# A mixture of experts whose second product is turned around: split form, weights spread by DMA, a second GELU for the high part

**Trace summary.** One profiled execution on the slowest core, in us unless ns is written; L12 is line 12 of the kernel. 1 busy time (PEld: TensorE's weight loads), 2 busy tenths in 40 slices (PEclk: granted clock), 3 DMA queues, 4 the chain that ended last, 5 costly groups with the idle time before them and its releaser, 6 DMA issues. The chain is left out here.

```text
span 2544.9 us, 45412 instructions
## 1 busy us (share of the span) xinstructions
PE 2255.7 (89%) x13784; PEld 1596.9 (63%) x13784; DVE 1770.9 (70%) x4779; ACT 1386.0 (54%) x2519; POOL 441.3 (17%) x470
## 2 busy tenths in 40 slices
PE   5888787878998998899999999999998488888878
PEld 3444455543333333699989989899997355556647
DVE  4887888877888886656565655655556677777756
ACT  2444322225777777466555555655555366666654
POOL 1222134430000000110011000110000333333331
PEclk9999889888999999899999999999999699999989
DMA  3000000000000000200000010000000000000001
GB/s 84 0 0 0 1 0 0 0 0 1 1 1 0 1 0 1 67 0 0 16 18 0 0 34 1 0 0 1 0 0 0 17 18 18 22 17 22 21 5 33
DMA packets 22458, 25.58 MB, mean 10 GB/s; under 512 B 4017, under 2 KB 12862, under 8 KB 22334
## 3 DMA queue, kind: packets, MB, share of 16 engines
q1 hardware_dynamic: 18282, 20.78, 3.0%
q10 hardware_dynamic: 4052, 3.39, 0.5%
HBM read 13.67 MB, written 2.10 MB: 6 GB/s over the span
## 5 line engine op out<-in xcount | busy, mean ns | idle before, releaser
L1443 ACT ACTIVATE a_probs<-a_bank 128x512 f32<-128x512 f32 (+3 forms) x1024 | 480.2, 520 | 175.3 <-PE a_bank L1258 84.2
L1837 PE MATMUL moe_bank<-moe_w,moe_hT 128*128 128x128 f32 x4096 | 475.5, 276 | 0.0
L1837 PEld LDWEIGHTS moe_bank<-moe_w,moe_hT 128*128 128x128 f32 x4096 | 467.3, 192 | 2.5
L1889 ACT ACTIVATE moe_hT<-moe_bank,moe_b 128x512 f32<-128x512 f32 x512 | 349.6, 689 | 218.9 <-PE moe_bank L1828 215.4
L1640 DVE TENSOR_REDUCE a_maxima<-a_best_scores 128x2 f32<-128x1024 f32 x256 | 303.5, 1221 | 68.9 <-PE a_best_scores L1237 68.8
L1636 DVE CUSTOM_DVE_ANT_0 a_best_scores<-a_best_scores,a_after_q 128x512 f32<-128x512 f32 (+3 forms) x512 | 239.9, 518 | 122.8 <-PE a_best_scores L1234 114.3
L2013 DVE SCALAR_TENSOR_TENSOR all_xm<-moe_bank,moe_cw,all_xm 128x128 f32 x512 | 143.9, 344 | 208.4 <-PE moe_bank L1837 208.3
L128 POOL TENSOR_TENSOR all_ln_rstd<-all_ln_var,all_minus_half 128x4 f32<-128x4 f32 x75 | 77.3, 1031 | 1029.7 <-DVE all_ln_var L117 1028.4
L1272 PE MATMUL a_bank<-a_probs,a_vaug 128*32 128x512 f32 (+3 forms) x2048 | 239.5, 541 | 9.6 <-ACT a_oT L1405 5.7
L1826 PE MATMUL moe_bank<-moe_xe_hi,moe_w_hi 128*128 128x512 f32 x512 | 211.4, 413 | 5.2 <-DVE moe_xe_lo L1984 3.0
L1827 PE MATMUL moe_bank<-moe_xe_lo,moe_w_hi 128*128 128x512 f32 x512 | 201.2, 393 | 0.0
(11 more groups left out here) (306 smaller groups left out, 3935.6 us busy)
## 6 DMA issues: line engine op xcount, KB each, us to landing
a_k_one<-a_k_st SPq DMA_DIRECT2D x128, 64.0 KB, 2.0
moe_w<-L_ffn_w SPq DMA_DIRECT2D x4, 1024.0 KB, 5.2
out<-all_x SPq DMA_DIRECT2D x8, 256.0 KB, 2.3
load_raw<-L_ffn_We SPq DMA_DIRECT2D x1, 512.0 KB
all_w<-L_ffn_w ACTq DMA_DIRECT2D x2, 256.0 KB
all_w_hidden<-L_attn_W_hidden ACTq DMA_DIRECT2D x1, 256.0 KB
load_raw<-L_attn_qkv_w SPq DMA_DIRECT2D x1, 192.0 KB
load_raw<-L_attn_W_qkv SPq DMA_DIRECT2D x1, 192.0 KB
```

The lines of the kernel that those rows point to most:

```text
L1443: act.activation(probs[kt][:, h, weights(kt, rows(kt))], bank[:, rows(kt)], ACT.Exp, scale=SCALE)\
L1837: last = pe.matmul(bank[:, t * P:(t + 1) * P], hT[e % 2][:, f, t * P:(t + 1) * P], w2[wpar][:, e, f, :], start=(f == 0), stop=(f == F - 1))
L1889: act.activation(hT[e % 2][:, f, :], bank[:, :], ACT.Gelu, bias=b1[par][:, e * F + f:e * F + f + 1]).then_inc(to_act.free, 1)
```

**Starting point.**

| what | value |
|---|---|
| time, median of 3 runs | 2543.76 us (2537.97 to 2556.17) |
| the profiled execution: time, span | 2546.65 us, 2544.9 us |
| busy over the span: TensorE, VectorE, ScalarE, GpSimd | 89%, 70%, 54%, 17% |
| mean granted TensorE clock | 0.951 |
| ScalarE copy of a 128x512 bank (L1873), 4x512 bank | 597 ns, 572 ns |
| VectorE difference to fp32r, 128x512 (L1984) | 711 ns |
| GpSimd product, 128x512, in layer 1 (L817) | 1379 ns |
| bias product on TensorE (L1849), 28 steps | 32.3 us |
| load of 1 MB of expert weights, issue to landing | 5.2 us |

**Computes.**

```python
        def _moe_layer(x, rw, rb, g, b, w1, b1, w2, b2):
            logits = jnp.einsum('bsh,he->bse', x, rw) + rb
            probs = jax.nn.softmax(logits, axis=-1)
            vals, idx = jax.lax.top_k(probs, K)
            vals = vals / vals.sum(axis=-1, keepdims=True)
            mu = x.mean(axis=-1, keepdims=True)
            xc = x - mu
            xhat = xc * jax.lax.rsqrt((xc * xc).mean(axis=-1, keepdims=True) + EPS)
            xe = xhat[None] * g[:, None, None, :] + b[:, None, None, :]
            h = jax.nn.gelu(jnp.einsum('ebsh,ehf->ebsf', xe, w1) + b1[:, None, None, :], approximate=False)
            y = jnp.einsum('ebsf,efh->ebsh', h, w2) + b2[:, None, None, :]
            expert_out = x[None] + y
            comb = jnp.einsum('bsk,bske->bse', vals, jax.nn.one_hot(idx, E, dtype=x.dtype))
            return jnp.einsum('bse,ebsh->bsh', comb, expert_out)
        x = hidden_states
        for l in range(L):
            x = _moe_layer(x, router_w[l], router_b[l], ln_g[l], ln_b[l], w1[l], b1[l], w2[l], b2[l])
        return x
```

**Modification.** The second product is turned: w2 becomes the stationary side, in high and low parts, and the GELU's result the moving one, 12 matmuls of 512 columns for an expert in place of 16 float32 products of 128 columns. ScalarE runs each GELU a second time from PSUM with an fp32r output, which is the high part; VectorE (10 of 16) and GpSimd (6 of 16) subtract it for the low part. The result has features on the partitions, so the tokens' weights are turned, copied and spread over 128 partitions by four DMAs for each step; VectorE adds the bias b2 and multiplies by the weight, GpSimd adds the four experts, and TensorE turns the sum back in the next step, where VectorE adds it to the residual. The norm's scale is multiplied into w1 once a round on VectorE, its bias is carried through w1 by 16 one-column matmuls a round, and w1 and w2 are single-buffered. The weights of the two best experts come from a Tanh of half the logits' difference in place of an Exp and a division.

```diff
...
-    chain.link(dve.tensor_scalar(chosen, rank, 2.0, None, ALU.is_lt))
+    chain.link(dve.tensor_scalar(chosen, rank, 2.0, worth, ALU.is_lt, ALU.mult))
...
+    B2 = E * F
+    ON_POOL = ((0, 1), (1, 1), (1, 2), (2, 1), (3, 1), (3, 2))
+    ON_DVE = tuple((e, f) for e in range(E) for f in range(F) if (e, f) not in ON_POOL)
+    XT, RT, CT = range(3)
...
+        xc, xh, xT = sb("xc", [P, T, D]), sb("xh", [P, T, D]), sb("xT", [P, N])
+        x_hi, x_lo = pair("x_hi", [P, N], F32R), pair("x_lo", [P, N], F32R)
+        h = sb("h", [P, F, N])
+        h_hi, h_lo = pair("h_hi", [P, F, N], F32R), pair("h_lo", [P, F, N], F32R)
+        v, acc = sb("v", [P, E, N]), pair("acc", [P, N])
+        w1, w2 = sb("w1", [P, E, F * P]), sb("w2", [P, E, F * D])
+        w1_hi, w1_lo = sb("w1_hi", [P, E, F * P], F32R), sb("w1_lo", [P, E, F * P], F32R)
+        w2_hi, w2_lo = sb("w2_hi", [P, E, F * D], F32R), sb("w2_lo", [P, E, F * D], F32R)
+        logits, masked, rank, half, sigma, cw = (sb(n, [P, T, E]) for n in ("logits", "masked", "rank", "half", "sigma", "cw"))
...
+        token_bank, line_bank = bank[0], bank[1]
+        hidden_ring, y_ring = Ring(sem, "hidden", bank[2:6], E * F), Ring(sem, "y", bank[6:8], E)
...
+            for first, last in ((0, L - 1), (L - 1, L)):
+                def steps(layer, sums):
+                    with eng.Fori(0, NB // 2 - 1, 1) as two:
                         for par in range(2):
...
+                            step("plain", layer, 2 * two + par, par)
+                    step("sum" if sums else "plain", layer, NB - 2, 0)
+                    step("split" if sums else "last", layer, NB - 1, 1)
+                if first == 0:
+                    with eng.Fori(first, last, 1) as layer:
+                        steps(layer, True)
+                else:
+                    steps(first, False)
+            end()
...
+        def low_done(s, e, f):
+            for done, mine in ((low_dve, ON_DVE), (low_pool, ON_POOL)):
+                if (e, f) in mine:
+                    return done, s * len(mine) + (mine.index((e, f)) + 1 + len(mine))
...
+            sp.dma_start(w1[:, :, :], a["L2_ffn_w1"][0].rearrange("e d f -> d e f")).then_inc(w1_in, 16)
+            sp.dma_start(w2[:, :, :].rearrange("p e (c h) -> p e c h", h=D),
+                         a["L2_ffn_w2"][0].rearrange("e (c p) h -> p e c h", p=P)).then_inc(w2_in, 16)
+            for s in range(L * NB):
+                layer = s // NB
+                sp.wait_ge(token_free, token_turn(s, CT) + 1)
+                if s:
+                    sp.wait_ge(y_ring.free, y_ring.drained(s - 1, E - 1))
+                for e in range(E):
+                    sp.dma_start(cwb[:, e, :], cwT[e:e + 1, :].unsqueeze(1).broadcast_to([1, P, N])).then_inc(cw_in, 16)
+                if s % NB == 0 and layer < L - 1:
+                    sp.wait_ge(bias_kept, layer + 1)
+                    sp.wait_ge(w1_split, (layer + 1) * E)
+                    sp.dma_start(w1[:, :, :], a["L2_ffn_w1"][layer + 1].rearrange("e d f -> d e f")).then_inc(w1_in, 16)
+                    sp.wait_ge(w2_split, (layer + 1) * E)
+                    sp.dma_start(w2[:, :, :].rearrange("p e (c h) -> p e c h", h=D),
+                                 a["L2_ffn_w2"][layer + 1].rearrange("e (c p) h -> p e c h", p=P)).then_inc(w2_in, 16)
...
+            def sum_biases(layer, turn_):
+                pe.wait_ge(w1_in, 16 * (layer + 1))
+                pe.wait_ge(line_free, turn_)
+                for e in range(E):
+                    for f in range(F):
+                        last = pe.matmul(line_bank[:, e * F + f:e * F + f + 1], w1[:, e, f * P:(f + 1) * P],
+                                         k.vec[:, bass.ds(layer * E + (V_B + e), 1)], start=True, stop=True)
+                last.then_inc(line_full, 1)
...
+            def body(kind, s, layer, b, par):
                 def hidden(e):
...
+                    pe.wait_ge(w1_split, layer * E + (e + 1))
                     for f in range(F):
...
+                        bank, turn_ = hidden_ring.job(s, par, e * F + f)
                         chunk = slice(f * P, (f + 1) * P)
...
+                        pe.wait_ge(hidden_ring.free, turn_)
+                        pe.matmul(bank[:, :], w1_hi[:, e, chunk], x_hi[par][:, :], start=True, stop=False)
+                        pe.matmul(bank[:, :], w1_hi[:, e, chunk], x_lo[par][:, :], start=False, stop=False)
+                        pe.matmul(bank[:, :], w1_lo[:, e, chunk], x_hi[par][:, :], start=False, stop=True)\
+                          .then_inc(hidden_ring.full, 1)
                 def project(e):
-                    bank, turn_ = to_dve.job(s, par, Y + e)
...
-                            last = pe.matmul(bank[:, t * P:(t + 1) * P], hT[e % 2][:, f, t * P:(t + 1) * P],
-                                             w2[wpar][:, e, f, :], start=(f == 0), stop=(f == F - 1))
...
+                    bank, turn_ = y_ring.job(s, par, e)
+                    pe.wait_ge(y_ring.free, turn_)
+                    pe.wait_ge(w2_split, layer * E + (e + 1))
+                    for f in range(F):
+                        chunk = slice(f * D, (f + 1) * D)
+                        pe.wait_ge(hidden_ring.free, hidden_ring.drained(s, e * F + f))
+                        pe.matmul(bank[:, :], w2_hi[:, e, chunk], h_hi[e % 2][:, f, :], start=(f == 0), stop=False)
+                        pe.matmul(bank[:, :], w2_lo[:, e, chunk], h_hi[e % 2][:, f, :], start=False, stop=False)
+                    for f in range(F):
+                        pe.wait_ge(*low_done(s, e, f))
+                        last = pe.matmul(bank[:, :], w2_hi[:, e, f * D:(f + 1) * D], h_lo[e % 2][:, f, :],
+                                         start=False, stop=(f == F - 1))
+                    last.then_inc(y_ring.full, 1)
+                more = kind != "last"
+                next_layer = layer + 1 if kind == "split" else layer
+                pe.wait_ge(line_free, line_turn(kind, s, layer, "bias" if kind == "sum" else "out"))
                 hidden(0)
...
+                if more:
+                    turn_x(s + 1)
+                if kind == "sum":
+                    sum_biases(layer + 1, line_turn(kind, s, layer, "bias"))
                 hidden(1)
...
+                turn_out(s, 1 - par, line_turn(kind, s, layer, "out"))
+                if more:
+                    route(s + 1, next_layer)
                 project(0)
...
+                if more:
+                    turn_xh(s + 1, line_turn(kind, s, layer, "xh"))
                 hidden(2)
...
                 project(1)
                 hidden(3)
+                if more:
+                    turn_weights(s + 1)
                 project(2)
                 project(3)
...
+            def end():
+                turn_out(L * NB, 1, line_turn("last", L * NB - 1, L - 1, "out") + 1)
+            run(pe, ahead, body, end)
...
-                act.activation(cw[par][:, :, :], logits[:, :, :], ACT.Exp).then_inc(exp_ready, 1)
...
+            def tanh(n, layer):
+                act.wait_ge(bias_kept, layer + 1)
+                act.wait_ge(centred, n + 1)
+                act.activation(sigma[:, :, :], logits[:, :, :], ACT.Tanh).then_inc(sigma_ready, 1)
+            def keep_bias(n, par, layer):
+                act.activation(bias[par][:, :], biases[:, bass.ds(layer, 1), :].rearrange("p l n -> p (l n)"), ACT.Copy)\
+                   .then_inc(bias_sum, 1)
+            def copy_weights(n, cleared):
+                act.wait_ge(token_full, token_turn(n, CT))
+                if cleared is not None:
+                    act.wait_ge(cw_in, cleared)
+                act.activation(cwT[:, :], token_bank[0:E, :], ACT.Copy).then_inc(token_free, 1)
...
+            def body(kind, s, layer, b, par):
+                more = kind != "last"
+                next_layer = layer + 1 if kind == "split" else layer
                 def gelu(e):
+                    act.wait_ge(y_ring.free, y_ring.drained(s, e - 2))
                     for f in range(F):
...
-                        act.activation(hT[e % 2][:, f, :], bank[:, :], ACT.Gelu,
-                                       bias=b1[par][:, e * F + f:e * F + f + 1]).then_inc(to_act.free, 1)
...
+                        bank, turn_ = hidden_ring.job(s, par, e * F + f)
+                        act.wait_ge(hidden_ring.full, turn_)
+                        act.wait_ge(*(low_done(s, e - 1, f) if e else low_done(s - 1, E - 1, f)))
+                        b1 = bias[par][:, e * F + f:e * F + f + 1]
+                        act.activation(h[:, f, :], bank[:, :], ACT.Gelu, bias=b1)
+                        act.activation(h_hi[e % 2][:, f, :], bank[:, :], ACT.Gelu, bias=b1).then_inc(hidden_ring.free, 1)
+                act.wait_ge(bias_sum, s + 1)
                 gelu(0)
...
+                if more:
+                    copy_x(s + 1)
                 gelu(1)
...
+                if more:
```

(216 more changed lines are left out.)

216 lines of the change are left out of this document (46 added, 170 removed).

**After the run.** Slower: a run takes 33.2% more time than it did.

| | before | after |
|---|---|---|
| time, median | 2545.32 us (4 runs) | 3390.95 us (3387.49 to 3392.89, 4 runs) |
| ratio | | 1.3316, 95% interval 1.3266 to 1.3366 |
| profiled execution, span | 2544.9 us | 3385.7 us |
| one step of the mixture | 28.7 us | 54.8 us |
| mean granted clock over the span | 0.951 | 0.841 |

The kernel became 846 us slower. The loss is in the mixture: it starts at about 1040 us in both traces, and the stages behind it take 581 us in both.

What follows compares the result with a forecast made beforehand. TensorE bounds the mixture; after the change TensorE and ScalarE are nearly full and tied together. 32 x 2.3 = 74 us gained, about 8 given back: 2544 - 66 = 2478 us, range 2435 to 2540 us.

Steps and rivals of the forecast that it cites:

- The step that failed: Mixture step: spread weights, 1 MB, have ten microseconds before first use; 1 MB weight loads land in 5.2 us.
- The rivals in the prediction: Slower, 0.11: Tanh table loads, plus spread weights or GpSimd's late differences stalling 1.5 us; 30.4 us a step, 2610 us.
- The Tanh's table loads: Router weights in the mixture: Tanh might bring table loads as Exp did, 2 x 1.28 us a step.
- A step of 26.3 us: Mixture step after the change, from following the orders of TensorE and ScalarE: 26.3 us, against 28.6 us before.
- near 18 us: VectorE's work in one mixture step, claimed to stay near 18 us.
- ScalarE busy for 23.7 of the 26.3 us: ScalarE in a mixture step: doubled GELUs 21.4 us, with copies of 0.6, 0.6, 0.57 us and small ones 23.7 us.
- The price of one GELU: ScalarE in the mixture: each GELU taken twice, 32 x 0.67 = 21.4 us a step.
- TensorE's own work: TensorE in a mixture step: 3.4 us less, bias product (1.15 us) gone, turn back (0.5 us) added; about 24.8 us.
- About 8 us given back: Whole kernel: bias sums, unbuffered splits at three layer changes and a longer start and end cost about 8 us.
- TensorE bound the mixture before: Kernel before, 1200 to 1300 us: TensorE busy throughout; ScalarE 55%, VectorE 60%, GpSimd 9%.
- One expert's second product in the new form: TensorE in the mixture: 12 split matmuls take 2.75 us in place of 3.6 us; 4 x 0.85 = 3.4 us less a step.

**Why the prediction was wrong.**

**The main cause of the measured outcome** is the source of the four DMAs that spread the tokens' weights over 128 partitions. Each reads one row of 2 KB in one partition 128 times, and the four partitions are neighbours. Together they move 27 GB/s, the last of the four lands some 40 us after the first is issued, and every step of the mixture takes 54.8 us in place of 28.7. With the same row read from DRAM the kernel took 2574.9 us in place of 3390.95: 816 of the 846 us. With as many bytes read from all 128 partitions of SBUF it took 2575.2 us (one run), so it is neither the volume nor the packets of 2 KB nor the destination.

**The step that failed** said that the spread weights, 1 MB a step, have ten microseconds before their first use, and set beside it that a load of 1 MB of expert weights lands in 5.2 us; so it put their cost at nothing. The time to first use was right, and even a little short: with the DRAM source the first weighing starts some 14 us after the first of the four DMAs is issued, and VectorE never waits for one. The price was taken from a transfer of equal size whose source is all over DRAM. Size doesn't set the price here, the places read do: 27 GB/s from one partition or four neighbours, 97 from sixteen neighbours, 380 from all. The Trainium skill, page "SBUF — State Buffer", section "Door 1: The DMA port swizzle (why `[64,N]` ≈ `[32,N]`)", says that DMAs reach SBUF through 16 ports and that partitions 0 to 3 lie behind the same one; its table puts partitions 0 to 15 behind four. The page gives 435 GB/s for the 16, and an estimate from it is 27 GB/s for one and 109 for four. The trace agrees for one port (27); for four it has 97 and for all 380, so there the measurement is lower.

**The rivals in the prediction** were too small. It named the spread weights as a danger, together with GpSimd, and gave both 1.5 us a step; the weights alone took 26 us. The Tanh's table loads, the other half of that rival, came to three loads of 1.28 us in each of the first three rounds of eight steps and none in the fourth, not two loads a step.

**A step of 26.3 us** was the second miss, hidden under the first. With the DRAM source a steady step took 28.3 us, beside 28.7 before. I had followed ScalarE and TensorE through the step and had checked VectorE by its sum alone, "near 18 us". That left out waits of ScalarE for things that VectorE hands over. I had ScalarE busy for 23.7 of the 26.3 us, which leaves 2.6 us for its wait where one step gives way to the next. In a steady step of the kernel with the DRAM source, one without a table load or a change of round, ScalarE is busy for 20.5 us and waits 2.1 us at that place, and three more waits take 5.6 us: 2.2 us for the turned tokens, 2.0 us for the weighing of expert 0, 1.45 us for that of expert 1.

The wait for expert 0 comes from VectorE's order. It weighed expert 0 only behind the addition of the last sum and the top-two chain, 12 small operations that take 2.4 us. With the weighing moved ahead of the chain that wait fell to 0.2 us, a steady step took 27.0 us, and the kernel 2543.7 us, 27 to 31 us less. The 2.2 us for the turned tokens, which stand behind the same addition, and the 1.45 us for expert 1 stayed.

Both waits for a weighing are also stricter than the data ask for. They keep the GELUs from overwriting high parts, and the last to read those is TensorE, not the weighing. The timeline with the DRAM source has TensorE's last four matmuls on expert 0 end at 1142.2 us, and the weighing for whose end the GELUs wait start at 1146.02:

```profile
1141.09 1.08 PE L1898 MATMUL moe_bank<-moe_h_lo,moe_w_hi 128*128 128x512 f32 x4
...
1146.02 0.75 DVE L2142 SCALAR_TENSOR_TENSOR moe_v<-moe_bank,moe_bias,moe_cwb 128x512 f32<-128x512 f32 x1
```

A kernel whose GELUs wait for TensorE there was not tried.

**The price of one GELU**, 0.67 us, was near the 0.69 us of the kernel before, where a new result of TensorE came every 0.69 us and the GELUs followed it. Back to back they start 0.57 us apart in the changed kernels, so the doubled GELUs cost ScalarE 18 us a step and not 21.4. This error hid part of the one before. A smaller slip: the terms given for TensorE's own work, 28.6 less 3.4 and 1.15 and plus 0.5 us, make 24.6 us and not 24.8.

**About 8 us given back** for the changes of round, the start and the end was too little. With the DRAM source the steps at the three changes of round took 36.2, 36.3 and 35.5 us, and the ones two before them 31.6, 30.9 and 30.2: together about 31 us above steady steps. The timeline at such a change shows the splitting of w1 on VectorE. Its first half takes 0.48 us for two of the experts and 1.53 us for the two in which GpSimd, which splits w2 beside it, had started an operation 0.03 us earlier. Then comes a wait of 3.85 us that the profile puts to issue. How much of the 31 us comes from either was not tried.

```profile
1271.20 0.48 DVE L2110 TENSOR_SCALAR moe_w_hi<-moe_w,all_vec 128x512 fp32r<-128x512 f32 x1
...
1277.59 1.29 POOL L2011 TENSOR_TENSOR moe_w_lo<-moe_w,moe_w_hi 128x512 fp32r<-128x512 f32 x1
1277.62 1.53 DVE L2110 TENSOR_SCALAR moe_w_hi<-moe_w,all_vec 128x512 fp32r<-128x512 f32 x1
...
1281.43 1.53 DVE L2110 TENSOR_SCALAR moe_w_hi<-moe_w,all_vec 128x512 fp32r<-128x512 f32 x1
...
1287.83 0.29 DVE L109 BATCH_NORM_STATS2 all_ln_stats<-all_xm 128x6 f32 x1 [3.85 <-issue]
```

**The sum without the slow source** closes. Over the 31 intervals between one step's copy of the weights and the next the kernel with the DRAM source takes 920.6 us and the kernel before 892.1 us: 28.5 us more, and the spans of the two traces differ by 28.2 us. Against the predicted 2478 us, the missing 97 us are about 64 for the step (32 x 2.0), 10 for the table loads of six steps outside the changes of round, which take about 1.65 us more than the others, and 23 for the changes of round (31 less the 8 that were allowed for them with start and end).

**What was right:** TensorE bound the mixture before. One expert's second product in the new form takes 2.72 us until the next operation starts, as it was priced (2.75 us). That gain did not show while the other engines' order set the step: TensorE was busy 91% of the time from 1100 to 1900 us with the spreading left out but for the first step, and nearly 100% before.

**What to carry to other kernels.**

Before a DMA is priced by its size, ask from how many partitions it reads: a row of one partition spread over 128 moved 27 GB/s, and 256 KB of it landed in 25.9 us, where as much from a row in DRAM took 3.8 us. Busy DMA engines at a small GB/s are the sign of it in the page. And when a change fills two engines, walk a step through every engine that hands something over, in its own order, the one with room to spare too: there a result that ScalarE was waiting for stood behind 2.4 us of small operations that were not yet urgent.

**What the runs showed of the hardware.**

- DMA throughput from SBUF followed the partitions read: 27, 97 and 380 GB/s for one partition in each of four DMAs (0 to 3), for partitions 0 to 15 and for all 128, with the DMA engines shown as busy in all three.
- With a 2 KB row of DRAM read 128 times by each of four DMAs in a row, these moved up to 410 GB/s and were never waited for.
- When TensorE stood idle for 25 us in each step, the granted clock was 0.76 as the mean of 100 us. It was 0.50, the lower level (1.2 GHz), from 2023.0 to 2025.7 us, right behind such a wait, where matmuls start 0.42 us apart, and 0.98 in the 9.7 us behind that, where they start 0.23 us apart. With the waits gone it was 0.96 to 1.00 in windows of 100 us.
- The splitting operation of VectorE on fp32, from SBUF to SBUF, took 0.48 us when no operation of GpSimd had started before it and 1.53 us when one had started 0.03 us earlier. The Trainium skill, page "SBUF — State Buffer", section "SBUF: two separate sides", calls the pair of ports that the two share an exclusive lock: a VectorE operation in a mode that uses both ports, or with two inputs in SBUF beside a GpSimd operation that reads SBUF, and a GpSimd operation exclude each other, and the one that starts first holds the pair for its whole instruction. The added 1.05 us, a little less than the 1.29 us of GpSimd's operation, agree.
